# Both halves of the turned probabilities taken by VectorE in layer 0, and unread products behind the dispatch lists

**Profile.** How to read it: one execution, slowest core, us unless ns; L and a number is a source line. 1 busy time by engine, 2 the same in 40 slices (tenths; PEclk the granted TensorE clock), 3 DMA queues, 4 the chain that set the end, 5 groups by cost and what they waited for, 6 DMA issues and landing times. The chain is left out here.

```text
span 882.8 us, 18169 instructions
## 1 busy us (share of the span) xinstructions
PE 572.3 (65%) x5779; PEld 462.7 (52%) x5779; DVE 536.9 (61%) x1773; ACT 358.2 (41%) x940; POOL 325.8 (37%) x404
## 2 busy tenths in 40 slices
PE   0799931389996198883399616888608998871650
PEld 0477720168875187772178615777505875550540
DVE  4288958747775744441656494655454887578454
ACT  0599736146651032222131104455404875630450
POOL 3177730234320167773100004777605432000350
PEclk9799955579985589997578557999957999985795
DMA  6000007450001011113330101111230000100115
GB/s 197 1 2 3 3 0 295 126 191 2 3 2 48 6 43 51 51 48 68 94 156 1 49 0 34 48 51 51 45 95 1 3 3 2 37 13 0 25 30 149
DMA packets 37249, 44.60 MB, mean 51 GB/s; under 512 B 4992, under 2 KB 29568, under 8 KB 36416
## 3 DMA queue, kind: packets, MB, share of 16 engines
q1 hardware_dynamic: 30816, 31.38, 11.1%
q0 software_dynamic: 5504, 11.28, 5.2%
q10 hardware_dynamic: 864, 1.10, 0.4%
HBM read 32.21 MB, written 11.53 MB: 50 GB/s over the span
## 5 line engine op out<-in xcount | busy, mean ns | idle before, releaser
L1250 POOL DMA_INDIRECT xg<-XN,idx_t x92 | 91.6, 995 | 195.3 <-DVE idx_t L1265 161.6
L1343 PE MATMUL PT<-w,probs 128*128 128x128 f32 x640 | 90.7, 286 | 19.2 <-DVE w L1278 8.0
L1351 PE MATMUL S<-xgT,w 128*128 128x128 f32 x688 | 98.2, 289 | 2.1 <-ACT xgT L1312 2.1
L1343 PEld LDWEIGHTS PT<-w,probs 128*128 128x128 f32 x640 | 79.6, 195 | 27.1 <-issue 20.0
L1254 POOL DMA_INDIRECT YS<-ys,goal_t x80 | 82.1, 1026 | 28.9 <-issue 21.3
L1351 PEld LDWEIGHTS S<-xgT,w 128*128 128x128 f32 x688 | 90.0, 204 | 4.2 <-ACT xgT L1312 4.2
L252 POOL TENSOR_TENSOR kexp<-kT,consts 128x512 f32<-128x512 f32 x48 | 49.9, 1040 | 102.3 <-ACT qT L344 98.7
L1312 ACT COPY xgT<-bankA 128x128 f32<-128x128 f32 x89 | 23.6, 265 | 153.3 <-PE bankA L1357 153.2
L174 DVE TENSOR_REDUCE rowmax<-S 128x16 f32<-128x1024 f32 x48 | 58.6, 1221 | 39.3 <-PE S L397 39.1
L128 POOL TENSOR_TENSOR rstd<-x_base,minus_half 128x8 f32<-128x8 f32 (+1 forms) x12 | 17.7, 1477 | 150.1 <-DVE x_base L119 150.1
L96 PE MATMUL S<-wts,consts 128*128 128x512 f32 x30 | 24.0, 956 | 74.6 <-DVE x L1388 50.3
(11 more groups left out here) (301 smaller groups left out, 1345.6 us busy)
## 6 DMA issues: line engine op xcount, KB each, us to landing
WA<-in_moe SPq DMA_DIRECT2D x1, 4096.0 KB, 14.7
WB<-in_moe SPq DMA_DIRECT2D x16, 256.0 KB, 5.8
WA<-in_moe SPq DMA_DIRECT2D x4, 1024.0 KB, 7.8
probs<-YS SPq DMA_DIRECT2D x6, 512.0 KB, 5.7
kexp<-YS SPq DMA_DIRECT2D x6, 512.0 KB, 6.7
YS<-xg SPq DMA_DIRECT2D x1, 2048.0 KB, 22.9
XN<-probs SPq DMA_DIRECT2D x6, 256.0 KB, 2.4
XN<-kexp SPq DMA_DIRECT2D x6, 256.0 KB, 2.4
```

The lines of the kernel that those rows point to most:

```text
L1250: nc.gpsimd.indirect_dma_start(m.xg[q][:], None, m.XN, bass.IndirectOffsetOnAxis(ap=m.idx_t[q][:], axis=0))\
L1343: out = nc.tensor.matmul(Y[p][:, 0:D], hT[p][:, k * P:(k + 1) * P], m.w2[p][:, k * D:(k + 1) * D], start=(k == 0), stop=(k == FC - 1))
L1351: out = nc.tensor.matmul(H_[q][:, k * P:(k + 1) * P], m.w1[q][:, k * P:(k + 1) * P], m.xgT[q][:], start=True, stop=True)
```

**Starting point.**

| what | value |
|---|---|
| median of three runs | 883.87 us (882.17 to 887.87) |
| profiled execution, its span | 884.48 us, 882.8 us |
| granted TensorE clock, mean | 0.806 |
| busy: TensorE, VectorE, ScalarE, GpSimd | 65%, 61%, 41%, 37% |
| 30 us from 60 to 90: TensorE, VectorE, ScalarE busy; clock | 27.98, 26.10, 27.32 us; 1.00 |
| 301 to 307.5 us (behind a dispatch): TensorE busy; clock | 0.00 us; 0.50 |
| L302, ScalarE copy of a left half, layers 0, 1, 3 | 48 times, median 585 ns |
| L196, VectorE copy of a right half, layer 0 | 16 times, mean 681 ns, starts 42.8 to 113.5 us |
| starts of L196, first four | 42.78, 47.29, 51.70, 56.45 us |
| starts of L196, last four | 100.67, 105.00, 109.08, 113.47 us |
| L708, VectorE tensor_scalar of two operations, 128x512 from PSUM | 742 ns |
| last list product of dispatch 1, first turned gather of its mlp | starts 299.99 us, 307.55 us |

**Computes.**

```
L0 attention: 16 heads of width 8; layernorm of x and ctx, softmax(clip(q k / sqrt(128))) v,
              layernorm, O + gelu(O Wo);      L0 ffn: fp8-quantised product
L1 attention: 16 heads, masked;               L1 ffn: 8 experts, top 2, gelu
L2 attention: linear (relu squared kernels);  L2 ffn: 8 experts, top 2, gelu (tanh)
L3 attention: 16 heads with biases;           L3 ffn: selu gate, 8 experts, top 2, selu
```

**Patch.** In layer 0, ScalarE no longer copies a half. VectorE takes the left half when it has been turned, then the right one, each as a `tensor_scalar` with a minimum of 1.0. In each of the three dispatches, TensorE issues three products of 128x128 by 128x512 (float32) after the four groups of list products; their result is read by nobody. The list of semaphores is cut to those that a layer uses.

```diff
-    names = [... one list for all layers ...]
+    names = [... those of all layers ...]
+    if L0:
+        names += ["clipped", "raw_ready", "stats_done", "eps_added", "pow_ready", "hat_done", "scaled_done", "ola_ready"]
+    else:
+        names += ["o_ready", "biased", *STATS]
+    if L1:
+        names += ["mask_in", "far_ready"]
...
             def take_turned_probs(t):            # VectorE
                 if not (L0 and there(t)):
                     return
-                dve.wait_ge(s.pt_done, 2 * t + 2)
-                upto(dve, s.pv_done, t - 1)
-                nc.vector.tensor_copy(m.PTs[:, F:2 * F], m.PT[:, F:2 * F]).then_inc(s.right_out, 1)
+                for r in range(2):
+                    dve.wait_ge(s.pt_done, 2 * t + r + 1)
+                    if r == 0:
+                        upto(dve, s.pv_done, t - 1)
+                    nc.vector.tensor_scalar(m.PTs[:, r * F:(r + 1) * F], m.PT[:, r * F:(r + 1) * F], 1.0, None,
+                                            ALU.min).then_inc(s.right_out if r else s.left_out, 1)
...
             def take_turned_probs(t):            # ScalarE
-                if not there(t):
+                if L0 or not there(t):
                     return
                 act.wait_ge(s.pt_done, 2 * t + 1)
                 upto(act, s.pv_done, t - 1)
                 nc.scalar.copy(m.PTs[:, 0:F], m.PT[:, 0:F]).then_inc(s.left_out, 1)
-                if not L0:
-                    act.wait_ge(s.pt_done, 2 * t + 2)
-                    nc.scalar.copy(m.PTs[:, F:2 * F], m.PT[:, F:2 * F]).then_inc(s.right_out, 1)
+                act.wait_ge(s.pt_done, 2 * t + 2)
+                nc.scalar.copy(m.PTs[:, F:2 * F], m.PT[:, F:2 * F]).then_inc(s.right_out, 1)
...
             for g in range(J // G):              # TensorE, dispatch
                 ...
                 out.then_inc(s.list_step, 1)
+            warm_up(nc, m, 3)
```

More of the change, by code:

```diff
@@ L146, in attention @@
     A, QKV = m.bankA, m.bankB
[L147 to L150, removed]
+    names = ["xn_ready", "xT_done", "xnT_ready", "qk_done", "v_done", "k_out", "v_out",
+             "kexp_ready", "scores_done", "max_done", "sub_done", "exp_done", "pt_done", "left_out", "right_out",
+             "pv_done", "rec_done", "oT_done", "oT_ready", "out_done", "x_done"]
+    if L0:
[4 more added lines that the diff above has]
+        names += ["mask_in", "far_ready"]
     steps = range(-5, T + lag)
```

**Predicted.** The prediction took VectorE and ScalarE as nearly level in layer 0's attention, and gathers as the limit in the first blocks. It summed 883.9 + 4.4 + 1.0 - 2.4 = 886.9 us and predicted 886.5, range 881.5 to 890.5.

**Effect.** Run time went up by 0.67%.

| | before | changed |
|---|---|---|
| median of 20 runs | 883.11 us (880.23 to 887.87) | 889.41 us (884.10 to 893.42) |
| ratio | | 1.0067, 95% interval 1.0046 to 1.0089 |
| profiled execution, its span | 884.48, 882.8 us | 887.66, 886.0 us |
| granted clock, mean | 0.806 | 0.818 |
| first row maximum of layer 0 to the first gelu behind it | 86.19 us | 88.45 us |

By the ratio the change costs 0.67%, which is 5.9 us of 883.1; the two medians lie 6.3 us apart. The time lies within the stated range, and it is clearly slower. The stretches of the table are differences of starts in the timelines.

The account below looks back on a forecast made before the run.

Parts of the forecast that it names:

- Products that end before the gather lands are free: In each dispatch, the added products run while TensorE idles 7 us on the gather, take about 5 us, end before it lands.
- The term of -2.4 us: Three dispatches, each 0.8 us shorter because the added products may raise TensorE's clock for the first expert blocks.
- They raise the clock for the first blocks: Behind each dispatch, the added products may raise TensorE's clock; a first-layer group costs 2.08 us there, 1.06 later; gain 0.8 us.
- The gathers do take over as the limit: In the first expert blocks, gathers limit at once despite a raised clock (VectorE still waits 1.08 us); gain 0.8 us per dispatch.
- VectorE's second copy costs 0.1 us in each middle tile: Layer 0's nine middle tiles: the 0.60 us copy exceeds VectorE's 0.51 us idle time by 0.09, so each grows about 0.1 us.
- the 5.0 of the forecast: Layer 0's attention: with the second copy, VectorE's work alone makes a step of about 5.0 us.
- +3.5 us in the first and last three steps: Layer 0's attention: VectorE's second copy adds 1.3 us over the first three steps and 2.2 us over the last three.
- +1 us for the minimum: Layer 0's copies: a minimum might cost 742 ns instead of 681, up to 1.9 us in all; half was taken.
- 5.4 us had been forecast: Layer 0's attention as a whole: +4.4 us for VectorE's second copy and +1.0 us for the minimum.
- the forecast's own base: Whole kernel before the change, taken as 883.9 us, to which the forecast's terms were added.

Follow-up runs that it names:

- the attention part: Changed kernel without the three added products per dispatch, both halves still copied by VectorE in layer 0: 885.20 us, ratio 1.001 against the kernel before.

**Why the prediction was right in its range and wrong in its main step.**

**The main cause.** The change costs 5.9 us by the ratio (1.0067, interval 1.0046 to 1.0089), and most of it comes from the place of the unread products. The dispatch ends with a point where all engines wait for each other. TensorE's last list product used to be done there more than 2 us before VectorE's last row; with three products behind it TensorE comes 2.78 us after VectorE (305.08 against 302.30 us in the first dispatch). The index copy, the gather and with them the whole expert block start later by that: 10.39, 9.12 and 9.69 us from the last list product to the first turned gather, instead of 7.56, 6.98 and 7.52. With the three products alone added to the kernel before, it took 891.07 us against 885.46 on the same chip (ratio 1.0084, 1.0048 to 1.0121). With one product instead of three, which ends before VectorE does, these stretches stayed at 7.52, 6.99 and 7.65 us. With the three issued behind the meeting point instead, the gather started as early as before (the index copy 4.13 us behind the last list product, against 4.12), and the kernel took 884.77 us (ratio 1.0005, 0.9975 to 1.0034).

**Products that end before the gather lands are free: wrong.** This is the step that failed. The forecast took the 7 us in which TensorE waits for the gather as one stretch of idle time, and saw that the products (5.35 us measured, about 5 expected) fit into it. But the gather isn't under way for all of it: in the kernel before, TensorE's last list product starts at 299.99 us and the gather is only issued at 304.73, behind the meeting point. The idle time was on both sides of that point, and the part ahead of it was only as long as VectorE's remaining work (2.4 us, from the end of the last list product at 300.49 us to 302.88). The row that tells it was in the trace of before: the index copy waits 1.23 us for `PEq L1058`, the line of the dispatch's block. The term of -2.4 us in the sum was really +6.3 (7.1 in the stretches, less 0.8 in the first eight blocks).

**They raise the clock for the first blocks: wrong as placed, right elsewhere.** In the changed kernel the granted clock is 0.96 (2.4 GHz for most of it) from 304.6 to 308.0 us, when TensorE has almost nothing to do, and 0.50 (1.2 GHz) again from 309.8 us, when the first gather is turned; the first-layer group takes 2.08 us as before. With the products behind the meeting point they end just as the gather lands, the group takes 1.16 us, and the first eight blocks of the three expert blocks take 3.9 us less in all. That bears out the size that was expected of a raised clock in a well placed run (0.8 us per dispatch forecast, 1.3 measured). The gathers do take over as the limit, as forecast: TensorE waits 1.08 us for the third one there. But the products then hold up the first turned gather by 2.3 us in all, and the kernel as a whole is not measurably faster.

**VectorE's second copy costs 0.1 us in each middle tile: right in kind, a third too much.** The nine steps from 57.72 to 102.51 us take 44.79 us, against 44.22 in the nine of before; +0.6 us where 0.9 was forecast. VectorE's idle 0.51 us before the reciprocal is gone. Where no wait is left, the reciprocal starts 1.13 us behind the subtraction's start instead of 1.72 (79.01 to 80.14 us against 76.71 to 78.43), so that 0.59 us come back and not 0.51: the step from 77.81 to 82.72 us takes 4.91 us as before, and not the 5.0 of the forecast. ScalarE's relief (its busy time in the 40 us from 60 to 100 fell from 35.97 to 32.26 us) shortened nothing; its wait for what TensorE turned grew from 0.39 to 0.86 us in a middle step.

**+3.5 us in the first and last three steps, and +1 us for the minimum: oversized.** The first three grew by 0.7 us (4.95, 4.68 and 4.73 us, from 4.51, 4.41 and 4.75) and the last three by 0.8 (4.67, 4.68 and 4.25, from 4.33, 4.08 and 4.39). The forecast gave all of them VectorE's 5.0 us of a middle step. In these steps its own rows are shorter (the row maxima and their clipping hold it for 1.31 us, against 1.49 in a middle step), and a step that they fill takes 4.68 us. The one late step that was full before grew by the copy's 0.60 us (4.08 to 4.68). Early steps had waits of 0.23 to 0.34 us that took up a part of it, and the last step, which finds no maxima, still waits for TensorE and doesn't grow. The minimum takes the plain copy's time: median 678 ns, where 742 was feared. Layer 0 as a whole came to +2.3 us in the profile, where 5.4 us had been forecast. With both copies on VectorE and no added products the kernel had a ratio of 1.001 (0.998 to 1.0039), which doesn't tell 2.3 us from nothing.

**The sum.** The forecast was 883.9 + 5.4 - 2.4 = 886.9 us, told as 886.5. Two misses of opposite sign met in it: layer 0 was priced about 3 us too high, and the dispatches about 9 us too low (-2.4 against +6.3). That the time fell into the range is luck in good part: the forecast's own base and the two measured sizes give 883.9 + 2.3 + 6.3 = 892.5 us, above its upper end of 890.5. The measured rise is smaller than the sum of the trace's stretches (2.3 + 6.3 = 8.6 us against 5.9, 4.1 to 7.9 by the interval). Stretches of unchanged code ran up to 3.6 us shorter in the changed profile, at a higher granted clock. They were as short in the profiles of the two parts alone (27.75 and 77.13 us for the attention part, 27.95 and 76.90 for the three products, against 30.78 and 81.35), but not with one product (29.54 and 81.22 us) or with the products behind the meeting point (30.48 and 81.21). Whether the change brings a better clock there as a rule, or only in the single profiles that were taken, stays open. In the changed kernel a run's time goes with its clock: of its 20 runs, the six with a mean granted clock of 0.808 to 0.813 took 892.8 to 893.4 us, and the fourteen from 0.815 up took 884.1 to 891.8.

**What to carry to other kernels.**

Idle time of an engine across a point where all engines meet is two pieces of idle time. What was put into the first piece here was free only up to the end of the slowest other engine; look for the row that names a sequencer and a block's line as releaser, and compare the ends on each side of it. Products that shall raise TensorE's clock were of use here only where they ran until the work arrived: the clock that three of them had raised ahead of the meeting point was back at 1.2 GHz at the first use, and the same three behind it brought the first group from 2.08 to 1.16 us. They paid for it with a later first turned gather, and the kernel was level.

Moving a copy from a nearly full engine to another nearly full one moved the limit here and gained nothing. Price it by the idle time of the receiving engine in each kind of step, by that step's own rows.

**What the runs showed of the hardware.**

- A drain at the end of a block lasted until the engine's products were done: TensorE's was 0.53 us behind the list products, 2.35 to 2.37 us with one more 128x512 float32 product in flight and 4.95 to 5.64 us with three, though they write what nobody reads.
- The granted clock rose to 2.4 GHz as the three products ended (0.50 up to 304.6 us, 0.96 from there to 308.0) and was at 1.2 GHz again when the gather landed (0.50 from 309.8 us), after TensorE had idled for 4.71 us. The Trainium skill, page "TensorE: Matmul & The Clock Gate", part 1 on the clock gate, has the throttled state as the default that activity releases; the trace agrees, with 0.50 from 285.4 to 299.4 us, where TensorE was busy for 2.73 of 14 us.
- Layer 0's attention with the same code took 86.19, 86.58, 86.35 and 89.12 us in four profiles of kernels that differ elsewhere, with a granted clock of 0.75, 0.72, 0.75 and 0.69 between 100 and 125 us. The same page of the Trainium skill says in its part 1 that the number of slow products differs from run to run of the same kernel. The runs fit that, though they count no products: 30 runs of the kernel before had mean granted clocks from 0.801 to 0.816.
- VectorE takes 128x512 float32 from PSUM in a median of 678 ns both as a minimum with a constant and as a copy.
